# Another instruction order in the recurrence, in the hand-over from cross attention to FFN, and inside the FFN step of a decoder layer

### Which function is being tuned?

```python
x = x + rwkv6(_layernorm(x), ...)        # token mixing with a decaying recurrence, 8 heads of 64
x = x + cross(_layernorm(x), ctx_2048, mask, ...)
x = x + ffn(_layernorm(x), w1, b1, w2, b2)

# rwkv6, after five mixes of x with its predecessor (w, k, v, r, g):
r = xr @ W_r.T;  k = xk @ W_k.T;  v = xv @ W_v.T;  g = silu(xg @ W_g.T)
w = time_decay + tanh(xw @ time_decay_w1) @ time_decay_w2
y = wkv6(r, k, v, w, time_faaaa)         # y_t = r_t (S + u k_t v_t);  S = exp(-exp(w_t)) S + k_t v_t
out = (group_norm(y) * g) @ W_o.T

# cross: 16 heads of 32, 128 context tokens
probs = softmax(where(attend, clip(q @ k.T / sqrt(32), -50, 50), masked))
delta = clip(residual_scale, 0, 0.3) * ((probs @ v) @ Wo.T + bo)
out = _layernorm(delta) * ln_gamma + ln_beta

# ffn: d_ff = 2048, w1 and w2 rounded to -1, 0, 1 times a scale, activations to 8 bits
h = gelu(bitlinear(x, w1, b1));  out = bitlinear(h, w2, b2)
def bitlinear(x, w, b):
    return activation_quant(_layer_norm(x)) @ weight_quant(w).T + b
```

### Which lines change?

In the recurrence, DVE multiplies mix 2 (the v branch) ahead of the group norm's statistics, sums it ahead of the scaling of y, and does mix 3 and its sum ahead of the gate of z; PE does the second half of the v product and mix 3 ahead of turning y; ACT copies v ahead of the affine step of z. In the hand-over, all five streams are written out: on PE the FFN's products of batches 0 and 1 stand between the last pair's scores, weighted sums and output product; DVE quantizes the last weight part and starts batches 0 and 1 between the clips, and carries the last pair's norm and residual between FFN steps 3 and 6. In the FFN step, PE turns x of batch n in step n between the halves of the output product, not in step n+1 ahead of everything. Batches 0 and 1 are turned into a bank of `P4`. The functions `gelu`, `copy_x`, `center`, `copy_h`, `square` on ACT, `project_out`, `high_out`, `load_ternary`, `load_residual` and `store` hold the code that stood in `step` before.

```diff
@@ -554,6 +554,12 @@
                                    bias=tdec[:, k:k + 1]).then_inc(ew_ready, 1)
                 act.wait_ge(ew_ready, NC * (q + 1))
                 act.activation(D[:, 0:2 * NC * T], D[:, 0:2 * NC * T], ACT.Exp, scale=-1.0).then_inc(decay_ready, 1)
+            if s_:
+                act.wait_ge(v_done, q + 1)
+                if q > 0:
+                    act.wait_ge(y_done, q)
+                    act.wait_ge(bonus_v, q)
+                act.activation(V[:, :, :].rearrange("p b c -> p (b c)"), X0[:, :], ACT.Copy).then_inc(v_ready, 1)
@@ -818,6 +818,13 @@
                 else:
                     pe.wait_ge(k_ready, q + 1)
                 token_major("v", half["v"], X0, 0)
+            if s_:
+                token_major("v", half["v"], X0, 1).then_inc(v_done, 1)
+            if f:
+                if s_:
+                    pe.wait_ge(r_ready, q + 1)
+                    pe.wait_ge(rk_ready, q + 1)
+                mix(p, 3, X1)
             if t_:
                 pe.wait_ge(y_scaled, r + 1)
                 if s_:
@@ -1100,35 +1100,36 @@
                 xf_sum(p, 1)
             if t_:
                 y_front(r)
+            if f:
+                mix(p, 2)
             if t_:
                 y_stats(r)
             if last:
                 x["split_weight"]("o")
             if f:
                 lo(p, 1)
-                mix(p, 2)
             if closing:
                 x["norm_shift"](0)
             if last:
                 x["norm_shift"](1)
-            if t_:
-                y_scale(r)
             if s_:
                 rk(q)
+            if f:
+                xf_sum(p, 2)
+            if t_:
+                y_scale(r)
             if closing:
                 x["split_weight"]("q")
             if last:
                 x["bounds"]()
                 x["sum_bias"]()
-            if f:
-                xf_sum(p, 2)
             if q == 0:
                 split_weight("g")
+            if f:
+                mix(p, 3)
+                xf_sum(p, 3)
             if t_:
                 z_gate(r)
-            if f:
-                mix(p, 3)
-            if t_:
                 dve.wait_ge(zh_ready, r + 1)
                 dve.tensor_tensor(half["r"][1][:, :, :], z, half["r"][0][:, :, :].bitcast(F32), ALU.subtract).then_inc(zl_ready, 1)
             if last:
@@ -1340,15 +1349,24 @@
             with sp.Fori(4, PAIRS) as p:
                 step(*(p - s if s else p for s in range(4)))
             step(None, PAIRS - 1, PAIRS - 2, PAIRS - 3)
+            load_ternary(PAIRS - 1)
             sp.wait_ge(v_done, PAIRS)
             sp.wait_ge(x_turned, PAIRS)
             sp.wait_ge(cl_ready, PAIRS)
             f["open"]()
-            step(None, None, PAIRS - 1, PAIRS - 2)
             f["rows"]()
-            step(None, None, None, PAIRS - 1)
+            for n in range(2, 4):
+                f["step"](n)
+            load_residual(PAIRS - 2)
+            store(PAIRS - 2)
+            load_residual(PAIRS - 1)
+            for n in range(4, 7):
+                f["step"](n)
+            store(PAIRS - 1)
+            for n in range(7, B - 2):
+                f["step"](n)
             sp.wait_ge(x2_out, 16 * PAIRS)
-            f["rest"]()
+            f["rest"](B - 2)
@@ -1368,11 +1386,12 @@
             run_to_last(pool, step)
             pool.wait_ge(v_done, PAIRS)
             f["open"]()
+            f["step"](0)
             step(None, None, PAIRS - 1, PAIRS - 2)
-            f["step"](0)
+            for n in range(1, 4):
+                f["step"](n)
             step(None, None, None, PAIRS - 1)
-            f["step"](1)
-            f["rest"]()
+            f["rest"](4)

@@ -1456,20 +1481,32 @@
...
+            last = PAIRS - 1
             run_to_last(act, step)
-            step(None, None, PAIRS - 1, PAIRS - 2)
-            copy_delta(PAIRS - 1)
-            f["step"](1)
-            normalize_delta(PAIRS - 1)
-            f["rest"]()
+            copy_delta(last - 1)
+            f["copy_x"](0)
+            attend(last, 0)
+            normalize_delta(last - 1)
+            attend(last, 1)
+            f["gelu"](0)
+            f["copy_x"](1)
+            f["center"](0)
+            f["square"](0)
+            high_out(last)
+            f["gelu"](1)
+            f["center"](1)
+            copy_delta(last)
+            f["copy_x"](2)
+            f["copy_h"](0)
+            f["square"](1)
+            f["step"](4)
+            normalize_delta(last)
+            f["rest"](5)
@@ -1632,16 +1672,25 @@
...
+            last = PAIRS - 1
             run_to_last(pe, step)
-            step(None, None, PAIRS - 1, PAIRS - 2)
-            step(None, None, None, PAIRS - 1)
-            pe.wait_ge(ternary, PAIRS)
-            pe.wait_ge(o_ready, 2 * PAIRS)
+            project_out(last - 1)
+            scores(last, 0)
             pe.wait_ge(k_ready, NC * PAIRS)
             pe.wait_ge(v_ready, PAIRS)
-            f["step"](1)
+            f["turn_x"](0)
+            scores(last, 1)
+            pe.wait_ge(ternary, PAIRS)
+            f["product"](0)
+            weigh(last, 0)
+            weigh(last, 1)
+            f["turn_x"](1)
+            f["product"](1)
+            project_out(last)
+            pe.wait_ge(o_ready, 2 * PAIRS)
+            f["turn_x"](2)
             pe.wait_ge(delta, PAIRS)
-            f["rest"]()
+            f["rest"](3)
@@ -1804,16 +1853,30 @@

         def rest(f):
             dve.wait_ge(setup, 8)
+            last = PAIRS - 1
             run_to_last(dve, step)
-            step(None, None, PAIRS - 1, PAIRS - 2)
+            quantize(last)
             f["open"]()
             f["step"](0)
-            last_stats(PAIRS - 1)
+            clip(last, 0)
+            last_stats(last - 1)
+            last_norm(last - 1)
+            clip(last, 1)
             f["step"](1)
-            last_norm(PAIRS - 1)
-            last_gain(PAIRS - 1)
-            add_last(PAIRS - 1)
-            f["rest"]()
+            attended(last, 0)
+            attended(last, 1)
+            low(last, os_, o[:, :, :, :].rearrange("p k b t -> p (k b t)"), oh_ready, ol_ready)
+            last_gain(last - 1)
+            add_last(last - 1)
+            f["step"](2)
+            f["step"](3)
+            last_stats(last)
+            last_norm(last)
+            f["step"](4)
+            f["step"](5)
+            last_gain(last)
+            add_last(last)
@@ -1861,6 +1924,7 @@
     Hp = psum["F"][:, :, :].rearrange("p j c -> p (j c)")
     TH = S[:, 0:2, :].rearrange("p j c -> p (j c)").bitcast(BF16).rearrange("p (k t) -> p k t", t=T)
     TX = S[:, 2, :].bitcast(BF16).rearrange("p (k t) -> p k t", t=T)
+    TX_first = psum["F"][:, 3, :].bitcast(BF16).rearrange("p (k t) -> p k t", t=T)
     O = S[:, 3, :]
     w1q = persist["wq"][:, 0:4, :]
     w2q = persist["wq"][:, 4:8, :].rearrange("p a (b c) -> p (a b) c", c=C)
@@ -1971,91 +2039,124 @@
...
     def tensor(pe):
-        def step(f, t, m, b, o):
-            if t is not None:
-                if t == 0:
-                    pe.wait_ge(s_ident, 1)
-                pe.wait_ge(s_xm, t + 1)
-                if t >= 1:
-                    pe.wait_ge(s_pT_ready, t)
+        def turn_x(f):
+            if f == 0:
+                pe.wait_ge(s_ident, 1)
+            if f == 1:
+                pe.wait_ge(s_gelu, 1)
+            pe.wait_ge(s_xm, f + 1)
+            if f >= 1:
+                pe.wait_ge(s_pT_ready, f)
+            for k in range(NC):
+                mm = pe.transpose(turned(f)[:, k, :], low_half(xm[f % 2], P * k, P), identb[:, :])
+            mm.then_inc(s_x_turned, 1)
+            pe.wait_ge(s_piece, 3 * (f + 1))
+            pe.transpose(turned(f)[:, NC, :], pieces[f % 2][:, :], identb[:, :]).then_inc(s_p_turned, 1)
+
+        def turn_h(b):
+            pe.wait_ge(s_gm, b + 1)
+            if b >= 1:
+                pe.wait_ge(s_hT_ready, b)
+            for k in range(NF):
+                mm = pe.transpose(TH[:, k, :], low_half(gm, P * k, P), identb[:, :])
+            mm.then_inc(s_h_turned, 1)
+
+        def product(t):
+            pe.wait_ge(s_xT_ready, t + 1)
+            if t >= 1:
+                pe.wait_ge(s_gelu, t)
+            if t == 0:
+                pe.wait_ge(rows_in, 9 * 16)
+            pe.wait_ge(s_pT_ready, t + 1)
+            for n in range(FF // C):
+                cols = slice(C * n, C * n + C)
                 for k in range(NC):
-                    mm = pe.transpose(TX[:, k, :], low_half(xm[t % 2], P * k, P), identb[:, :])
-                mm.then_inc(s_x_turned, 1)
-                pe.wait_ge(s_piece, 3 * (t + 1))
-                pe.transpose(TX[:, NC, :], pieces[t % 2][:, :], identb[:, :]).then_inc(s_p_turned, 1)
-            if b is not None:
-                pe.wait_ge(s_gm, b + 1)
-                if b >= 1:
-                    pe.wait_ge(s_hT_ready, b)
-                for k in range(NF):
```

(167 more changed lines are left out.)

### Where does the old version spend its time?

The page is one execution under the profiler, slowest core; times in us unless marked ns, Lnnn a source line. Parts: engine busy times, 40 slices in busy tenths (PEclk is TensorE's granted clock), DMA queues, the critical chain, the costliest instruction groups (busy, mean ns, idle before and its releaser), DMA issues.

```text
span 1045.8 us, 18930 instructions
## 1 busy us (share of the span) xinstructions
PE 928.1 (89%) x7690; PEld 749.4 (72%) x7690; DVE 787.7 (75%) x1205; ACT 488.8 (47%) x687; POOL 145.6 (14%) x210
## 2 busy tenths in 40 slices
PE   2568989899898998989989989999999855999996
PEld 1557879789797897978879878788888642454452
DVE  5868869678696786967556466898888795788874
ACT  4445342543525435153331343454544325789884
POOL 3001021110211102110010200000000102334331
PEclk9689999999998999989995899999999968899998
DMA  9311011020110200104122032023332212222220
GB/s 261 102 61 41 15 38 61 11 82 21 31 62 12 81 22 31 42 12 140 53 70 92 1 122 101 28 110 107 120 120 81 76 57 81 70 73 92 92 71 31
DMA packets 36952, 72.47 MB, mean 69 GB/s; under 512 B 6467, under 2 KB 7235, under 8 KB 35851
## 3 DMA queue, kind: packets, MB, share of 16 engines
q1 hardware_dynamic: 35754, 68.29, 19.5%
q0 software_dynamic: 1120, 3.10, 1.1%
HBM read 57.76 MB, written 12.58 MB: 67 GB/s over the span
## 4 chain that ended last, share of the span: by engine, by line
PE 66%; DVE 17%; issue 7%; ACT 3%; POOL 3%; DMA 2%; SPq 0%; DVEq 0%; POOLq 0%; ACTq 0%
PE S L674 11%; PE P L62 11%; PE P L63 9%; PE P L64 9%; PE S L650 3%; DVE E L1683 2%; PE S L1510 2%; DVE xf L919 2%; PE S L1543 2%; PE S L1511 1%; PE S L1515 1%; PE S L62 1%; PE S L64 1%; PE S L63 1%; PE S L1530 1%
## 5 line engine op out<-in xcount | busy, mean ns | idle before, releaser
L674 PE MATMUL S<-R,K 64*128 64x64 f32 x1792 | 122.2, 290 | 1.7 <-DVE K L965 1.3
L674 PEld LDWEIGHTS S<-R,K 64*128 64x128 f32 x1792 | 114.3, 203 | 12.5 <-issue 5.0
L2043 PE MATMUL P<-wq,xqT 128*128 128x512 bf16 x256 | 69.0, 394 | 6.6 <-ACT xqT L1990 4.7
L370 POOL TENSOR_TENSOR sm<-sm,mhalf 128x16 f32<-128x16 f32 x8 | 30.6, 3827 | 289.1 <-DVE sm L1012 289.1
L2051 PE MATMUL S<-wq,hqT 128*128 128x512 bf16 x256 | 60.8, 393 | 4.8 <-ACT hqT L2002 4.8
L1683 DVE TENSOR_SCALAR E<-S,upper 128x2048 f32<-128x2048 f32 x16 | 37.6, 2349 | 34.8 <-PE S L1530 34.6
L962 DVE TENSOR_TENSOR R<-R,D 128x256 f32<-128x256 f32 x96 | 40.8, 425 | 25.5 <-PE S L674 24.3
L919 DVE TENSOR_TENSOR xf<-P,xx 128x1024 f32<-128x1024 f32 x40 | 48.8, 1221 | 14.4 <-PE P L627 13.9
L1689 DVE RECIPROCAL rec<-S 128x512 f32<-128x512 f32 x16 | 53.6, 3350 | 0.4 <-PE S L1545 0.2
L1387 ACT ACTIVATE E<-E 128x2048 f32<-128x2048 f32 x16 | 30.6, 1914 | 46.1 <-DVE E L1683 46.1
L2051 PEld LDWEIGHTS S<-wq,hqT 128*128 128x128 bf16 x256 | 25.6, 101 | 37.0 <-ACT hqT L2002 5.1
(11 more groups left out here) (278 smaller groups left out, 2752.0 us busy)
## 6 DMA issues: line engine op xcount, KB each, us to landing
wch<-in_wff SPq DMA_DIRECT2D x32, 256.0 KB, 3.2
cwch<-in_wff SPq DMA_DIRECT2D x8, 1024.0 KB, 7.1
xt<-in_x SPq DMA_DIRECT2D x8, 512.0 KB, 4.5
y<-in_x SPq DMA_DIRECT2D x8, 512.0 KB, 3.9
out<-y SPq DMA_DIRECT2D x8, 512.0 KB, 3.4
cxt<-out SPq DMA_DIRECT2D x8, 512.0 KB, 4.3
ct<-in_ctx SPq DMA_DIRECT2D x8, 512.0 KB, 5.2
cxr<-out SPq DMA_DIRECT2D x8, 512.0 KB, 7.0
```

The costliest lines, as they stand in the source:

```text
L674: mm = pe.matmul(ps[:, par, b, k, :], K[head_rows(par), r % 2, T * g:T * g + T], right_tokens(par, g, i), start=True, stop=True)
L2043: pe.matmul(Hp[:, cols], xqT[t % 2][:, k, :], w1q[:, k, cols], start=k == 0, stop=False)
```

### What were the times without the change?

| | |
|---|---|
| time, median of 3 runs | 1038.3 us (1037.97 to 1045.57) |
| the profiled execution | 1047.6 us, its span 1045.8 us |
| PE busy / PE weight loads busy | 928.1 us (89%) / 749.4 us (72%) |
| DVE busy | 787.7 us (75%) |
| ACT busy | 488.8 us (47%) |
| POOL busy | 145.6 us (14%) |
| mean granted PE clock | 0.931 of full speed |
| chain that ended last | PE 66%, DVE 17%, issue 7%, ACT 3%, POOL 3%, DMA 2% |

### Faster or slower?

The kernel now needs 3.2% less time.

The changed kernel takes 1008.5 us (median of 4 runs, 1004.8 to 1023.1), before 1039.3 us; the ratio is 0.968, 95% interval 0.962 to 0.974. The profiled execution has a span of 1007.3 us against 1045.8 us.

The account below looks back on a forecast made before the run. The prediction took PE to bound most of the kernel, idling for order where the change acts; 13 us (recurrence), 9 us (hand-over) and 4 us (FFN) sum to 26 us, from 1039.3 us to a forecast 1012 us, range 999 to 1028 us.

Parts of the forecast that it names:

- Step 1: Recurrence, each pair: mix 2 ahead of the statistics takes about 2.9 us off PE's 3.4 us wait before the v product.
- Step 2: Recurrence, each full pair: PE's waits shrink 3.7 us, but DVE's chain through gate, ACT and normalization limits the gain to 2.2 us.
- Step 3: Recurrence as a whole: six full pairs at 2.2 us each give 13 us.
- Step 4: Hand-over, last pair's first clip to FFN step 2: 14 us earlier, about 5 us given back inside FFN steps, 9 us net.
- The case against in the forecast: Hand-over gains nothing, last output product over 20 us later, recurrence keeps its period: 1040 us; chance of within 1% 0.10.
- Step 5: FFN batches: x turned a step ahead, ACT centers right behind gelu, the wait for gm goes, about 4 us.

### Why was the prediction right, and which steps of it were not?

The time was forecast as 1012 us, in a range of 999 to 1028 us; it is 1008.5 us. The direction and the sum hold: 26 us forecast, some 30 us measured. The parts of the sum do not, and that it came so near is in part luck: the recurrence gave some 20 us where 13 were counted, the FFN step 6.5 where 4 were, the hand-over 3 where 9 were. Below, "levels" are the first masked product of a pair's scan; from one pair's levels to the next is its period.

**Main cause.** The recurrence's order. With it alone the kernel took 1017.1 us against 1038.1 us at the same mean clock; with everything but it, 1029.0 us. Before, PE waited 3.4 us in each pair ahead of the v product, the granted clock fell to half in the wait or within 2 us behind it, and the 12 products up to the turn of y took 4.2 to 5.1 us instead of 2.9 us. Three moves together end this: mix 2 early on DVE, the second half of v and mix 3 on PE while POOL's power (3.8 us) runs, and on DVE r times k ahead of the scaling of y. The first alone gave nothing, the first two 9 us (1029.4 us at 0.947 against 1038.7 us at 0.946), none of it in the full pairs; that r times k is the third is read from the timeline of that run. Then y is turned 1.1 us earlier in the usual pair, and the period goes from 64.6 to 62.4 us. What the slow products alone cost is shown by a run in which nothing was moved and the wait was only filled with 14 useless products: 62.9 us a pair, and 1031.2 us against 1045.1 us by median. The full change gets there in part by another way: its turn of y starts only when DVE has scaled y, 0.4 us later than in the filled kernel, and it gains 1.0 us a pair on ACT and DVE behind the turn.

**Step 1, mix 2 early takes 2.9 us of PE's wait away.** As a fact about that wait right (3.4 to 0.3 us), as a step of the sum wrong: moved alone it gave 1038.3 to 1038.8 us against 1038.1 us, since PE then waited the same 3.4 us for the scaled y, at the turn. And I priced only the wait, not the half clock behind it, although the 4.2 to 5.1 us for 12 products could be read in the trace of before.

**Step 2, a full pair gains only 2.2 us, as DVE's chain through the gate, the norm and ACT holds it.** The size is right, 64.6 to 62.4 us, and so is the limit. PE gained 5 to 6 us in a pair (3.1 us and 0.7 us of waits, 1.4 to 2.3 us of slow products), and most of it turned into new idle time and new slow products ahead of the levels: in one pair of the changed kernel PE is busy 4.56 of the 6 us from 346 us, and from 354.5 us its clock is at 0.50 for 3 us, where before it was busy all the time at 1.00. The two terms behind it are not right. I took 1.2 us from a sum moved away and 1.46 us from DVE's wait for PE in the levels. The sum gave 0.5 us, since DVE then has to wait for POOL's power; the wait stayed (5.9 us in four pairs before, 5.7 us after). The rest came from y turned 1.1 us earlier in the usual pair and 1.8 us in two, which I had not counted, and 0.5 us from ACT's copy of v, which no longer stands ahead of the next step of z; I had priced that copy only as a wait of PE.

**Step 3, six full pairs, 13 us in all.** Mis-sized: some 20 us. Five full pairs gave 10.8 us, but the last two steps gave 8.6 us where I counted one pair of 2.2 us. From pair 5 to pair 6 no batch is left to normalize, so the chain that holds the others is absent, and PE's whole gain comes through: 57.1 us instead of 63.3 us.

**Step 4, the hand-over gains 14 us and gives 5 us back, 9 us.** Mis-sized: 10.6 us up to FFN step 2 and 5.7 us back in steps 2 to 6; with the FFN's old step the hand-over is worth 3 us. A new wait stands in it, shown by the timeline after:

```profile
807.02 1.29 DVE L1781 TENSOR_SCALAR below<-cwch,bounds 128x2048 bf16<-128x2048 f32 x1 [6.91 <-DMA cwch<-in_wff]
...
814.21 2.35 DVE L1732 TENSOR_SCALAR E<-S,upper 128x2048 f32<-128x2048 f32 x1
...
843.01 0.69 DVE L2166 BATCH_NORM_STATS2 fst<-fxt 128x6 f32<-128x512 f32 x1
```

DVE now takes the last weight part first and stands 6.9 us for its transfer, so the last pair's first clip comes 38.3 us behind pair 6's, not 30.3 us as before, and PE, which turns batch 0 there, waits 8.3 us. The case against in the forecast was that the last clip would come behind the quantization and batch 0 and the hand-over gain nothing; this delay came, but did not cancel the gain. How much it costs was not tried.

**Step 5, the FFN gains 4 us because ACT no longer waits.** The mechanism is right (ACT's wait of 1.1 us a step is gone, the FFN step goes from 9.5 us on average to a steady 8.94 us from step 8 on), but the term was too small: with the old step the kernel took 1013.3 us against 1007.9 to 1009.1 us, and the profiles differ by 6.5 us. I had counted PE's wait for gm alone.

### What carries over to other kernels?

A wait of PE can cost slow products behind it beside its length; read both in the windows, in several pairs, before pricing it. When a wait is removed, look for the next thing that the same engine will wait for: one move gave nothing, the whole set gave 20 us, because each move alone left a gap at another place. And in an in-order stream, put an operation whose input comes late behind everything that does not need it, on every engine of the chain.

### What did the runs show of the hardware?

- Fourteen products of 512 columns that nobody reads made the kernel faster, by ratio 0.991 (0.988 to 0.995), since they kept PE at the full clock.
- The wait of 3.4 us was followed by slow products in each of the six full pairs, in the kernel before as with mix 2 alone. With mix 2 early and PE's order changed, but r times k left late on DVE, a wait of 1.75 us ahead of mix 3, with PE's clock at 1.00 before it, was followed by 3.5 us at 0.58 in one pair and the like in a second, while in the other four the clock stayed at 1.00. In the changed kernel PE's short waits ahead of the levels are followed by 3 us at 0.50 in one pair (354.5 to 357.5 us). So shorter waits have this price too, but not each time.
- The same instructions between the recurrence and the cross attention took 67.8 us at a mean clock of 0.73 and 56.4 us at 0.90. In the 5 us in which the clock fell, from 545 us, PE was busy for 4.41 us. Why it falls for so long there in some runs and not in others stays open.
